# Relation weights applied to per-relation sums instead of through a stored table, in a two-layer graph network on one core

**Profiler page.** The page is one execution under the profiler, slowest core; times in us unless marked ns, Lnnn a source line. Parts: engine busy times, 40 slices in busy tenths (PEclk is TensorE's granted clock), DMA queues, the critical chain, the costliest instruction groups (busy, mean ns, idle before and its releaser), DMA issues.

```text
span 1615.9 us, 25894 instructions
## 1 busy us (share of the span) xinstructions
PE 1095.4 (68%) x5840; PEld 910.4 (56%) x5840; DVE 521.3 (32%) x1707; ACT 1034.5 (64%) x2412; POOL 776.6 (48%) x829
## 2 busy tenths in 40 slices
PE   5555555555888847777777777777777777777774
PEld 4111111113876636666666666666666666666663
DVE  5899999996466610000000000000000000000002
ACT  6999999994027755555555555555555555555552
POOL 3000000000000047777777777777777777777773
PEclk9899999997899965555555555555555555555555
DMA  2000000002027731111111111111111111111111
GB/s 53 0 0 0 0 0 0 0 0 17 16 68 240 242 104 26 27 26 26 27 26 26 26 26 27 26 26 27 26 26 27 26 26 27 26 26 26 26 27 32
DMA packets 52858, 56.72 MB, mean 35 GB/s; under 512 B 26698, under 2 KB 26701, under 8 KB 52757
## 3 DMA queue, kind: packets, MB, share of 16 engines
q0 software_dynamic: 25856, 26.53, 7.9%
q1 hardware_dynamic: 23683, 28.92, 6.3%
q10 hardware_dynamic: 3282, 0.82, 0.3%
HBM read 29.11 MB, written 26.40 MB: 34 GB/s over the span
## 4 chain that ended last, share of the span: by engine, by line
POOL 37%; issue 33%; ACT 12%; PE 6%; DMA 5%; ACTq 3%; DVE 2%; SPq 1%; POOLq 1%; DVEq 0%
POOL adj L306 37%; ACT u L375 7%; DMA table<-u 3%; ACT away L375 3%; PE ps L617 3%; ACT u L470 1%; SPq L264 1%; ACTq L375 1%; ACTq L373 1%; PE ps L596 1%; ACT u L381 1%; PE ps L523 1%; DMA xs<-in_x 1%; POOLq L309 1%; DMA u<-adj 0%
## 5 line engine op out<-in xcount | busy, mean ns | idle before, releaser
L573 PE MATMUL ps<-adj 128*125 128x64 f32 x3232 | 728.3, 418 | 293.9 <-DMA adj<-table,idx 293.9
L306 POOL DMA_INDIRECT adj<-table,idx x808 | 762.7, 944 | 247.4 <-issue 245.9
L573 PEld LDWEIGHTS ps<-adj 128*125 128x125 f32 x3232 | 693.8, 329 | 328.4 <-DMA adj<-table,idx 163.5
L804 DVE TENSOR_TENSOR adj<-adj,ps 125x128 f32 x202 | 58.0, 287 | 962.4 <-PE ps L573 962.4
L406 ACT ACTIVATE adj<-adj,key 128x250 f32<-128x250 f32 x808 | 340.0, 491 | 4.3
L401 ACT CAST idx<-rows 128x4 int32 (+1 forms) x202 | 39.5, 197 | 400.3 <-PE ps L573 396.2
L552 PE MATMUL ps<-u 128*128 128x450 f16 x808 | 189.0, 355 | 154.6 <-ACT u L381 151.6
L327 POOL IOTA adj<- 128x250 f32 x1 | 0.3, 347 | 545.3 <-DMA table<-u 545.3
L410 ACT ACTIVATE adj<-adj 128x1000 f32<-128x1000 f32 x202 | 209.4, 1037 | 25.6 <-PE ps L573 2.9
L552 PEld LDWEIGHTS ps<-u 128*128 128x128 f16 x808 | 65.8, 97 | 277.6 <-issue 222.4
L734 DVE TENSOR_SCALAR u<-iota_k,u 128x450 f16<-128x450 f16 x808 | 216.3, 332 | 1.7 <-ACT adj L338 1.7
(11 more groups left out here) (146 smaller groups left out, 306.5 us busy)
## 6 DMA issues: line engine op xcount, KB each, us to landing
table<-u SPq DMA_DIRECT2D x100, 224.0 KB
adj<-table,idx POOLq DMA_INDIRECT x808, 2.4
table<-u SPq DMA_DIRECT2D x100, 26.0 KB
xs<-in_x ACTq DMA_DIRECT2D x1, 700.0 KB
u<-u SPq DMA_DIRECT2D x1, 528.0 KB, 4.3
u<-in_L_gnn_basis SPq DMA_DIRECT2D x2, 240.0 KB, 8.2
out<-adj SPq DMA_DIRECT2D x1, 364.0 KB
out<-adj SPq DMA_DIRECT2D x1, 336.0 KB
```

Of the source, the lines that this page charges most:

```text
L306: pool.indirect_dma_start(got[:, s, j, :], None, rows_of, bass.IndirectOffsetOnAxis(ap=idx[:, s, j:j + 1], axis=0)).then_inc(S.got[s], 16)
L573: last = pe.matmul(ps[0:LO, 2 * o + h, 0:D], oh2[:, o, j, h * LO:(h + 1) * LO], got[:, s, j, :], start=(j == 0), stop=(j == J - 1))
```

**Old kernel.**

| What | Before |
|---|---|
| Median of 3 runs (lowest to highest) | 1622.48 us (1619.7 to 1624.42) |
| The profiled execution's own time | 1617.77 us |
| Its span in the trace | 1615.9 us |
| Busy share of the span: PE, DVE, ACT, POOL | 68%, 32%, 64%, 48% |
| Granted TensorE clock, window stage (115 to 405 us) | 0.97 of full speed |
| Granted TensorE clock, second hop and table (482 to 608 us) | 0.87 |
| Granted TensorE clock, message stage (640 to 1600 us) | 0.50 |

**Task.**

```
rel_weight = einsum('rb,bio->rio', coeff, basis)            # 32 x 64 x 64
src_feats = x1[source_idx]                                   # 103125 x 64
for r in range(32):
    msg = src_feats @ rel_weight[r] * (edge_type == r)[:, None]
    out = out.at[target_idx].add(msg)
out = out / max(in_degree, 1)[:, None]
out = out + x1 @ self_weight + bias
x = layernorm(x1 + out)
```

**Modification.** The table, the products that filled it and the scaled fp16 copy of the relation matrices are gone. The layer norm's result is split into two fp16 parts (128 values, 256 bytes a row, as many bytes as a table row had), and these rows are stored to a small DRAM tensor; the gather reads them by source node, in the same 4 indirect DMAs of 128 rows for a group, into 7 buffers in place of 4. VectorE now makes the one-hots, over 18 places x 32 relations (576 columns, fp16), from column numbers that lie in PSUM. TensorE sums the gathered rows by place and relation (8 matmuls of 288 columns for a group); ScalarE copies these sums to SBUF in fp32; after 7 groups TensorE applies the 32 relation matrices to them in 32 fp32 matmuls of 126 columns. VectorE adds the results to an accumulator with features on the partitions, which TensorE transposes back at the end. The self weight has the identity added and the bias as a 65th row, so that one matmul gives `x1 + x1 @ self_weight + bias`, and ScalarE scales it by the in-degree. The scaling of the relation matrices inside the first hop goes, as does one of the edge lists made in the opening stage.

```diff
+BATCH = 7
+NB = -(-NG // BATCH)
+REST = NG - (NB - 1) * BATCH
+WR = W * R
+HZ = WR // 2
+BW = BATCH * W
...
+        x1_rows = nc.dram_tensor("x1_rows", (N, 2 * D), fp16, kind="Internal").ap()
...
+        got16 = inside(0, BATCH * J * 2 * D, fp16)[:, 0:BATCH * J * 2 * D].rearrange("p (s j d) -> p s j d", s=BATCH, j=J)
+        oh3 = adj_flat[:, 3 * ND:3 * ND + 2 * J * WR].rearrange("p (s j k) -> p s j k", s=2, j=J)
+        sums = inside(5, 2 * R * BW).rearrange("p (s r n) -> p s r n", s=2, r=R)
+        accT = inside(11, ND)[0:D, :]
...
+        iota_p = ps[:, 6, 0:HZ].bitcast(fp16)
...
+                sp.wait_ge(parts_ready, q + 1)
+                for f, t in NODES:
+                    sp.dma_start(x1_rows[q * LO + f:q * LO + t, :].rearrange("l (k d) -> l k d", k=2), x1_all[f:t, q, :, :]).then_inc(rows_stored, 16)
...
+            m1 = pool.value_load(passes[0:1, 0:1], min_val=1, max_val=N)
+            with pool.Fori(0, m1) as v:
+                def gather_rows(g, s):
+                    pool.wait_ge(MSG.idx_ready, v * NG + g + 1)
+                    pool.sem_inc(MSG.taken, 1)
+                    for j in range(J):
+                        pool.indirect_dma_start(got16[:, s, j, :], None, x1_rows,
+                                                bass.IndirectOffsetOnAxis(ap=idx[:, s, j:j + 1], axis=0)).then_inc(MSG.got[s], 16)
...
+                def number(g, s):
+                    act.copy(idx[:, s, :], sources[:, :, bass.ds(g, 1)].rearrange("p j o -> p (j o)")).then_inc(MSG.idx_ready, 1)
+
+                def keep_sums(g, k, b, z):
+                    act.wait_ge(MSG.sums_done, v * NG + g + 3)
+                    if k == 0:
+                        act.wait_ge(MSG.product, v * NB + b + 1)
+                    act.copy(sums[:, z, :, k * W:(k + 1) * W].rearrange("p r (h n) -> p r h n", h=2),
+                             ps[:, 2 * (g_parity(k, z)):2 * (g_parity(k, z)) + 2, 0:HZ].rearrange("p h (n r) -> p r h n", r=R)).then_inc(MSG.sums_kept, 1)
+
...
             for q in range(HI):
-                if q == 0:
-                    pe.wait_ge(rel16_made, 2)
...
+                pe.transpose(ps[0:D, 2 + q % 2, 0:LO], x1[0:LO, q % 2, :], ident[0:LO, 0:LO]).then_inc(x1_transposed, 1)
...
-                for c in range(4):
-                    if q >= 1:
-                        pe.wait_ge(table_copied, 4 * (q - 1) + c + 1)
-
-                    for k in range(2):
-                        last = pe.matmul(ps[0:LO, 3 + c, :], x1T[:, q % 2, 0:LO], rel16[:, k, c * 512:(c + 1) * 512], start=(k == 0), stop=(k == 1))
...
-            pe.wait_ge(table_copied, 4 * HI)
-            add_up_all(MSG)
+                if q >= 2:
+                    pe.wait_ge(self_kept, q - 1)
+                pe.matmul(ps[0:LO, 4 + q % 2, 0:D], x1T[0:D + 1, q % 2, :], self_part, start=True, stop=True).then_inc(self_product, 1)
...
+                def sums_of(g, k, s, nth):
+                    pe.wait_ge(MSG.oh_ready, v * NG + g + 1)
+                    pe.wait_ge(MSG.sums_kept, v * NG + g + 1)
+                    pe.wait_ge(MSG.got[s], nth * (16 * J))
+                    for j in range(J):
+                        for h in range(2):
+                            last = pe.matmul(ps[:, 2 * (k % 2) + h, 0:HZ], got16[:, s, j, :], oh3[:, k % 2, j, h * HZ:(h + 1) * HZ], start=(j == 0), stop=(j == J - 1))
+                    last.then_inc(MSG.sums_done, 1)
...
+                def product_of(b, z, n):
+                    pe.wait_ge(MSG.sums_kept, v * NG + b * BATCH + n + 2)
+                    pe.wait_ge(MSG.added, v * NG + b * BATCH + 1)
+                    for r in range(R):
+                        last = pe.matmul(ps[0:D, 4 + z, 0:n * W], relF[:, r * D:(r + 1) * D], sums[:, z, r, 0:n * W], start=(r == 0), stop=(r == R - 1))
...
+
+                with pe.Fori(0, NB // 2) as i:
+                    for k in range(2 * BATCH):
+                        sums_of(i * (2 * BATCH) + k, k, k % BATCH, v * (NB if k % BATCH < REST else NB - 1) + i * 2 + k // BATCH + 1)
+                        if k % BATCH == BATCH - 1:
+                            product_of(i * 2 + k // BATCH, k // BATCH, BATCH)
+                for k in range(REST):
+                    sums_of((NB - 1) * BATCH + k, k, k, v * NB + NB)
+                product_of(NB - 1, 0, REST)
+                pe.wait_ge(MSG.added, v * NG + NG + 8)
+            for q in range(HI):
+                last = pe.transpose(ps[0:LO, q // 7, q % 7 * D:(q % 7 + 1) * D], accT[:, q * LO:(q + 1) * LO], ident[0:D, 0:D])
+                if q == HALVES[0][1] or q == HI - 1:
...
                 if q == 10:
-                    dve.wait_ge(rel_doubled, 16)
-                    magnitude(1, relF, P)
+                    dve.wait_ge(biases_loaded, 48)
+                    step(dve.tensor_tensor(self_part[0:D, :], self_part[0:D, :], ident[0:D, 0:D], ALU.add))
                 if q == 11:
-                    scale(1)
+                    step(dve.memset(x1T[D:D + 1, :, :], 1.0))
+                if q == 12:
+                    dve.wait_ge(MSG.iota, 1)
+                    dve.wait_ge(rel_copied, 4)
+                    step(dve.tensor_copy(ps[:, 6, 0:HZ], iota_3.bitcast(fp32)))
...
-                    dve.nop().then_inc(rel16_made, 1)
-                if q >= 1:
...
+            with dve.Fori(0, m1) as v:
+                def one_hots3(g, s):
+                    dve.wait_ge(MSG.sums_done, v * NG + g + 1)
+                    for j in range(J):
+                        last = dve.tensor_scalar(oh3[:, s, j, :], iota_p, key3[:, j, bass.ds(g, 1)], None, ALU.is_equal)
...
+                def add_batch(b, z, n):
+                    base = [*firsts_of(b * BATCH, 4), *firsts_of(b * BATCH + 4, n - 4)]
+                    dve.wait_ge(MSG.product, v * NB + b + 3)
+                    for k in range(n):
+                        dve.wait_ge(MSG.added, v * NG + b * BATCH + k + 8)
+                        a = accT[:, bass.ds(base[k], W)]
+                        dve.tensor_tensor(a, a, ps[0:D, 4 + z, k * W:(k + 1) * W], ALU.add).then_inc(MSG.added, 1)
+
+                for g in range(2):
+                    one_hots3(g, g)
+                with dve.Fori(0, NB // 2) as i:
+                    for k in range(2 * BATCH):
+                        one_hots3(i * (2 * BATCH) + k + 2, k % 2)
```

More of the change, by code:

```diff
@@ L72, in __init__ @@
         self.step = sem(name + "_step")
+        self.shift = sem(name + "_shift")
+        self.spread = sem(name + "_spread")
         self.cleared = sem(name + "_cleared")
+class MessageSignals:
+    def __init__(self, sem):
+        self.iota = sem("msg_iota")
+        self.idx_ready = sem("msg_idx_ready")
+        self.taken = sem("msg_taken")
+        self.got = [sem(f"msg_got{i}") for i in range(BATCH)]
+        self.oh_ready = sem("msg_oh_ready")
+        self.sums_done = sem("msg_sums_done")
+        self.sums_kept = sem("msg_sums_kept")
+        self.product = sem("msg_product")
+        self.added = sem("msg_added")
+        self.next_windows_set = sem("msg_next_windows_set")
+        self.back = sem("msg_back")
 def build(nc, x, src, dst, typ, w, b, basis, coeff, selfw, bias, out):
@@ L89, in build @@
         feature_dram = nc.dram_tensor("feature_dram", (N, D), fp32, kind="Internal").ap()
-        table = nc.dram_tensor("table", (N * R, D), fp32, kind="Internal").ap()
+        x1_rows = nc.dram_tensor("x1_rows", (N, 2 * D), fp16, kind="Internal").ap()
         adj = sb("adj", [P, HI, ND], fp16)
@@ L107, in build @@
         raw = [tm(n, i32) for n in range(3)]
-        srcF, typF, keyF, key2F, hiF, dstF = (tm(n) for n in range(3, 9))
+        srcF, loF, keyF, key3F, hiF, dstF = (tm(n) for n in range(3, 9))
         eid = adj_flat[:, 18 * ND + 9 * 2 * TM:18 * ND + 9 * 2 * TM + 2 * GE].bitcast(fp32)
@@ L120, in build @@
         acc = inside(4, (HI + Q2) * D)
[L121 removed]
         iota_2 = inside(9, KW2)
         apart = inside(2, 2 * J * KW2).rearrange("p (s j k) -> p s j k", s=2, j=J)
[L124 to L127 removed]
+        key2 = inside(15, J * GP).rearrange("p (j g) -> p j g", j=J)
+        first_row, block_row, shift_row = (inside(k, GP)[0:1, :] for k in (20, 21, 22))
         columns_kept = inside(17, GP, i32)[32:33, :]
         ones = inside(18, HI * D).rearrange("p (h d) -> p h d", h=HI)
+        got16 = inside(0, BATCH * J * 2 * D, fp16)[:, 0:BATCH * J * 2 * D].rearrange("p (s j d) -> p s j d", s=BATCH, j=J)
+        oh3 = adj_flat[:, 3 * ND:3 * ND + 2 * J * WR].rearrange("p (s j k) -> p s j k", s=2, j=J)
+        sums = inside(5, 2 * R * BW).rearrange("p (s r n) -> p s r n", s=2, r=R)
+        accT = inside(11, ND)[0:D, :]
+        y = inside(14, HI * D).rearrange("p (h d) -> p h d", h=HI)
+        y2 = inside(16, HI * D).rearrange("p (h d) -> p h d", h=HI)
         u0 = sb("u0", [P, 2 * RW], fp16)
@@ L143, in build @@
         head = sb("head", [P, 2 * D + B + R], fp32)
-        bvec, biasvec = head[:, 0:D], head[:, D:2 * D]
+        bvec, self_part = head[:, 0:D], head[0:D + 1, D:2 * D]
```

(172 more changed lines are left out.)

63 lines of the change are left out of this document (19 added, 44 removed).

**Forecast.** GpSimd's 808 gathers were taken to bound the message stage at an unchanged 1010 us; starting them 42 us earlier and lengthening the end by about 17 us gave -25 us, so 1597 us, 8 times in 10 between 1577 and 1680.

**After the run.** Run time went down by 1.8%.

The changed kernel takes 1593.16 us (median of 4 runs, 1592.68 to 1593.97) against 1622.31 us before (4 runs): a ratio of 0.9822, 95% interval 0.9805 to 0.9839, 29 us less.

What follows compares the result with a forecast made beforehand.

Steps and rivals of the forecast that it cites:

- -42 + 17 = -25 us: Whole kernel: gathers start 42 us earlier, the end after the last gather grows about 17 us, sum -25 us.
- The length of the message stage does not change: Message stage: GpSimd's 808 indirect DMAs stay at 1.25 us apiece, 1010 us in all, about 35 us for 7 groups.
- The first gather starts 42 us earlier, near 541 us: Start of the message stage: without the table, the first gather moves from 583.5 us to near 541 us.
- the block: Second hop: a block is left with VectorE's norm, 3.15 us, or 79 us for 25 blocks against some 110.
- the scaling and the drain of the last stores: Before the first gather: relation-matrix scaling leaves the first hop (2.36 us of it one reduction), and the drain is shorter.
- The end grows by 17 us: After the last gather: 32 fp32 products, six adds and 25 transposes add about 17 us to sums of 3.6 us.
- the products: After the last gather: 32 fp32 products, 0.45 us each with 64 columns, at least 14 us at the low clock.
- The strongest way to slower: Message stage: TensorE at 0.50 clock, one-hots set the pace, 38 us for 7 groups, time near 1690 us; slower 0.29.
- The clock: TensorE in the message stage: may keep 0.50, though fewer fp32 records speak for higher; window stage's fp16 products ran at 0.97.

**Why the prediction was right.**

The main cause: the message stage runs at GpSimd's pace for an indirect DMA, 1.25 us each and 808 of them, in both kernels; the change starts that fixed stretch of 1008 us 38.3 us earlier, because no table has to be computed and stored first, and pays 13.1 us after it. The spans differ by 25.0 us; the medians went from 1622.31 to 1593.16 us, where 1597 had been forecast. The forecast was the sum -42 + 17 = -25 us. The mechanism of both terms held, but each was some 4 us too large; that their sum meets the spans' 25.0 us so closely is luck.

1. **The length of the message stage does not change.** Right. The gathers took 1007.7 us from first to last before and 1007.8 after, and 1007.5 us with the relation products done twice. With half of the gathers the kernel took 1169.54 us, so the gathers were the bound, and the next one lies at 20.3 us for 7 groups against 35.

2. **The first gather starts 42 us earlier, near 541 us.** Right in mechanism, 4 us too much: it started at 545.2 in place of 583.5 us. The 38.3 us are three pieces of the two traces: the first block's statistics start 6.7 us earlier (TensorE's pause of 5.1 us in the first hop's products, from 432.5 to 437.6 us, for the relation matrices' scaling is gone; up to it both traces were level, at 432.47 and 432.64 us, so the dropped edge list gave nothing); the 24 intervals up to the 25th block are 22.5 us shorter (4.38 to 3.44 us each); and from there to the first gather it is 5.6 in place of 14.7 us. The step that was off is the block: it was read as the 3.15 us from the first operation to the end of the last part in the kernel before. In the changed kernel that stretch takes 3.27 us and the next block starts 0.14 us after it; the repeat is 3.41 us, 0.26 us more, or 6.5 us in 25 blocks. So the forecast had some 31 us from the blocks and left 11 for the scaling and the drain of the last stores, where the traces have 22.5 and 15.8: two errors that partly cancel. The kernel before with three quarters of the table filled early confirms the table's part by a run: first gather and end both came 14.6 us earlier. The scaling's part is read from the traces alone.

3. **The end grows by 17 us.** Right in mechanism, 4 us too much. The mis-sized term is the products: 14 us or more had been expected, from 0.45 us for an fp32 matmul of 64 columns, and the last 32 took 8.02 us, 0.25 us each with 108 columns. The price came from matmuls with 125 columns of fp32 weights at a granted clock of 0.50; these have 64 columns of weights, and the clock rose while they ran. The windows view (from:to, us, busy us of each engine, PEclk, DMA share, GB/s) of the last products, at either level (a record that runs across the border counts in both):

```profile
1560.02:1563.87 3.85, 3.85 (x22) 3.85 (x23) 0.00 (x0) 0.00 (x0) 0.00 (x0) 0.50 0.00 0
1563.87:1568.04 4.17, 4.16 (x45) 3.95 (x43) 0.00 (x0) 0.00 (x0) 0.00 (x0) 1.00 0.00 0
```

At 0.50 a matmul of two records took some 0.36 us, and at full clock some 0.19. So 32 of them would have taken an estimated 11.5 us at the clock of the forecast: about 2.9 us of the error is the price, taken from another shape, and 3.5 us is the clock. The rest of the end (adds, transposes, the add from PSUM) grew by 5.1 us where some 3 had been allowed. Doing the products twice added 7.0 us to the last batch and 6.4 us to the span, so a microsecond of products in the last batch is nearly a microsecond of time, while in the other 28 batches it costs none.

4. **The strongest way to slower, a chain of one-hots and products at 38 us for 7 groups.** It did not happen, because both prices on which it rested, one-hots and products, were too high. One-hots of 576 fp16 columns from PSUM took 0.44 us and not 0.7, which had been scaled from an fp32 read of 450 columns in 0.62 us. The Trainium skill's page VectorE: DVE Perf Modes, section Why PSUM operands drop a tier, states that a PSUM operand caps the engine at two results a cycle, and at one for fp32; the trace is in keeping with it, in that 16-bit columns came from PSUM at 576 / 0.44 = 1.3 a ns and fp32 ones at 450 / 0.62 = 0.73, though in another operation. The batch's 32 products took 8.84 us where they were watched (1003.96 to 1012.80 us), not 19. With half of the gathers left out this chain did set the pace, and took 20.3 us for 7 groups at the full clock; and with all of them in place, 6.9 us more of products in every batch cost the stage nothing.

5. **The clock.** The forecast left open whether TensorE keeps 0.50 in this stage. In the batch shown here it rose and fell again. The windows view (from:to, us, busy us of each engine, PEclk, DMA share, GB/s) of the products, the groups just behind them, and the groups that wait for gathers:

```profile
1003.90:1012.80 8.90, 8.84 (x65) 8.68 (x66) 1.18 (x3) 0.02 (x1) 6.77 (x8) 0.80 0.16 27
1012.80:1018.60 5.80, 3.52 (x24) 2.17 (x24) 4.55 (x15) 1.53 (x5) 4.28 (x6) 0.93 0.16 27
1021.00:1038.00 17.00, 8.19 (x32) 4.09 (x32) 5.38 (x12) 2.21 (x6) 12.94 (x14) 0.50 0.15 27
```

The engine's clock rises to 2.4 GHz during the products and is back at 1.2 GHz where TensorE works in short bursts between gathers. It does not set the time of the stage, as GpSimd paces it at either level: with the products done twice the mean granted clock of the execution was 0.85 in place of 0.75, and the gathers still took 1007.5 us. Behind the last gather it does count, as the products at the end show.

**What to carry to other kernels.**

When one engine issues a fixed number of DMAs at a fixed price, work on the other engines is nearly free as long as it fits beside it (here 20 of 35 us for 7 groups); what counts is when that engine may start and what is left after its last DMA. Price a repeated block by its repeat in the trace, from one first operation to the next, and not by the sum of its parts. Price a matmul or a VectorE read from a row of the same operand type and shape, weights included: the fp32 row of 450 columns made 0.7 us of fp16 one-hots that took 0.44. And when a sum comes out right, compare its terms one by one: here two errors of 4 us cancelled.

**What the runs showed of the hardware.**

GpSimd's gathers hardly noticed these one-hots: with column numbers and one-hots both in SBUF, 268.2 us of VectorE work beside them lengthened the mean gather from 944 to 947 ns, 2.3 us in all, far from the 268 us that a block for the length of each one-hot could have cost. The same 8 matmuls of 288 columns took 2.10 us between gathers, at 1.2 GHz, and 1.07 us just behind the products (16 in 2.13 us), at 2.4 GHz. And the columns of the weights count in an fp32 matmul's price: at 1.2 GHz one of 64 columns with 125 columns of weights took 0.45 us (8 in 3.60 us), and one of 108 columns with 64 columns of weights some 0.36.
